# Sixteen-expert layer: rows sorted by expert through DRAM, one expert for each tile of 128 rows

### What is the reference?

```python
B_, T, D, I, E, TOP_K = 8, 512, 256, 128, 16, 2
def _mlp(x, wg, wu, wd):
    return (silu(x @ wg) * (x @ wu)) @ wd
s = sigmoid(h @ gate_w + gate_b)          # (8, 512, 16)
g, e = top_k(s, 2); g = g / g.sum(-1)     # two experts of each token
y = _mlp(h, shared_wg, shared_wu, shared_wd)
y += sum(g[..., c] * _mlp(h, experts_wg[e[..., c]], experts_wu[e[..., c]], experts_wd[e[..., c]]) for c in range(2))
out = x + h + y                           # x: the stage's other input, h: its normal input
```

### What does the change do?

The first block now also turns each tile of 128 tokens into rows (two float16 parts, then a destination and a gate: 258 words), ranks each row among those of its expert with a triangular product and a scan, and sends it twice with indirect transfers from GpSimd into that expert's region in DRAM: 64 such transfers of 128 rows, and 16 of padding rows. It runs the shared expert and the residual as well and keeps their sum in `XT`. The second block loads 80 tiles of 128 sorted rows (`MAXT`) in 20 groups of four, at rows that registers give, transposes them back, multiplies by the one expert of the tile, scales by the gate, and scatters 128 result rows of each tile with another indirect transfer. When all have landed it loads both results of every token, adds them and the kept sum, and stores. The loops over groups are written out. The removed lines are those of `moe_stage` above.

```diff
+def moe_stage(nc, XT, HT, gate_w, gate_b, swg, swu, swd, ewg, ewu, ewd, ident, out, rows_dram, found_dram):
+    TT=T//P; NT=NB*TT; RT=NT//2; REGION=NB*T+P; MAXT=2*NT+NE; ROW=D+2; DUMMY=2*NB*T
+    I32=mybir.dt.int32
...
+        tile_row=sb("tile_row",[1,MAXT],I32); tile_expert=sb("tile_expert",[1,MAXT],I32)
+        def base(b,half): return XT[:,half,b,:]
...
+            GS=2; groups=[[NE]]+[[GS*i+j for j in range(GS)] for i in range(NE//GS)]
...
+            xrow=sb1("xrow",[P,NT,ROW],I32); pad=sb1("pad",[P,NE,ROW],I32)
...
+                def scatter(r,c):
+                    for t in range(r*RT,(r+1)*RT):
+                        nc.gpsimd.indirect_dma_start(rows_dram[:,:],bass.IndirectOffsetOnAxis(row_of[:,c,t:t+1],0),xrow[:,t,:],None).then_inc(sent[c][r],16)
+                for c in range(2):
+                    for r in range(2):
+                        pool.wait_ge(row_lo,RT//2*(r+1))
+                        pool.wait_ge(addressed,r+1)
+                        pool.wait_ge(tagged,2*c+r+1)
+                        scatter(r,c)
+                pool.wait_ge(padded,4)
+                for e in range(NE):
+                    nc.gpsimd.indirect_dma_start(rows_dram[:,:],bass.IndirectOffsetOnAxis(pad_row[:,e:e+1],0),pad[:,e,:],None).then_inc(rest_sent,16)
+                for c in range(2):
+                    for r in range(2): pool.wait_ge(sent[c][r],16*RT)
+                pool.wait_ge(rest_sent,16*NE)
...
+                def to_logits(b):
...
+                    for k in range(2):
+                        last=nc.tensor.matmul(pl[0:NE,:],gw[:,k,:],HT[:,k,b,:],start=(k==0),stop=(k==1))
+                    last.then_inc(logits,1)
...
+                def turn_rows(q):
+                    if q: pe.wait_ge(row_lo,q)
+                    for i in range(2):
+                        b,j=divmod(2*q+i,TT)
+                        for k in range(2): last=nc.tensor.transpose(pr[:,i,k*P:(k+1)*P],HT[:,k,b,j*P:(j+1)*P],ident[:,:])
+                    last.then_inc(row_turned,1)
...
+                    pe.wait_ge(chosen,r+1)
...
+                    x=picked[:,:,:].rearrange("p t e -> p (t e)")
+                    nc.tensor.matmul(pc[:,0:RT*NE],before[:,:],x,start=True,stop=True,skip_group_check=True)
+                    nc.tensor.matmul(pc[:,RT*NE:2*RT*NE],all_ones[:,:],x,start=True,stop=True,skip_group_check=True).then_inc(counts,1)
...
+                def residual(b):
+                    if b: pe.wait_ge(kept[0],b); pe.wait_ge(kept[1],b)
+                    for tt in range(TT):
+                        for k in range(2):
+                            for s,src in enumerate((XT,HT)):
+                                nc.tensor.matmul(pa[:,tt//2,(tt%2)*D+k*P:(tt%2)*D+(k+1)*P],src[:,k,b,tt*P:(tt+1)*P],ident[:,:],start=(tt%2==0 and k==0 and s==0),stop=False,skip_group_check=True)
...
+                for b in range(NB):
+                    to_logits(b)
+                    if b: turn_rows(2*b); to_tokens(b-1)
+                    turn_rows(2*b+1)
+                    if b==NB//2+1: count(0)
+                to_tokens(NB-1)
+                upward(0)
+                count(1)
+                for b in range(NB):
+                    residual(b)
+                    downward(b)
+                    if b+1<NB: upward(b+1)
...
+                def high_rows(q):
+                    act.wait_ge(row_turned,q+1)
+                    nc.scalar.activation(row_parts(q,0,D),pr[:,:,:],ACT.Copy).then_inc(row_hi,1)
...
+                def low_rows(q):
+                    dve.wait_ge(row_hi,q+1)
+                    nc.vector.tensor_tensor(row_parts(q,D,2*D),pr[:,:,:],row_parts(q,0,D),ALU.subtract).then_inc(row_lo,1)
...
+                    done(nc.vector.tensor_copy(counted[:,:,1:RT+1],pc[:,RT*NE:2*RT*NE].rearrange("p (t e) -> p e t",e=NE))); after()
+                    done(nc.vector.tensor_tensor_scan(out=running[:,:,:].rearrange("p e t -> p (e t)"),data0=goes_on[:,:,:].rearrange("p e t -> p (e t)"),data1=counted[:,:,:].rearrange("p e t -> p (e t)"),initial=0.0,op0=ALU.mult,op1=ALU.add)); after()
+                    done(nc.vector.tensor_tensor(slot[:,:,:],pc[:,0:RT*NE].rearrange("p (t e) -> p t e",e=NE),running[:,:,0:RT].rearrange("p e t -> p t e"),ALU.add)); after()
...
+                def tag(r,c):
+                    if c: dve.wait_ge(sent[0][r],16*RT)
+                    t=slice(r*RT,(r+1)*RT)
+                    nc.vector.tensor_copy(xrow[:,t,D],dest[:,c,t])
+                    nc.vector.tensor_copy(xrow[:,t,D+1].bitcast(F32),gate[:,c,t]).then_inc(tagged,1)
...
+                for b in range(NB):
+                    dve.wait_ge(silu,b+1)
+                    if b: dve.wait_ge(hid_lo,b)
+                    nc.vector.tensor_tensor(tg[:,:],si[:,:],pu[:,:],ALU.mult).then_inc(product,1)
+                    dve.wait_ge(hid_hi,b+1)
+                    nc.vector.tensor_tensor(hid[:,1],tg[:,:],hid[:,0],ALU.subtract).then_inc(hid_lo,1)
+                    if b+1<NB: low_tokens(b+1)
+                    if 4+b<len(groups): low_weights(4+b)
+                    if b==1: tag(0,1)
+                    if b==3: tag(1,1)
+                    dve.wait_ge(acc_done,b+1)
+                    nc.vector.tensor_copy(base(b,1),pa[:,1,:]).then_inc(kept[1],1)
...
+            G=4; NG=MAXT//G; XB=4; YB=4
...
+            xt=sb2("xt",[P,XB,G,ROW],I32); xT=sb2("xT",[P,2,G,4,P],F16); si=sb2("silu",[P,2,512]); tg=sb2("tg",[P,2,512]); hid=sb2("hid",[P,2,2,512],F16)
+            yt=sb2("yt",[P,YB,G,D]); found=sb2("found",[P,2,2,TT,D]); ob=sb2("ob",[P,2,TT,D])
...
+            def _(sp):
+                for g in range(NG):
+                    if g>=XB: sp.wait_ge(scattered[g%XB],16*G*(g//XB))
+                    for i in range(G):
+                        r=sp.value_load(tile_row[0:1,g*G+i:g*G+i+1],min_val=0,max_val=NE*(REGION+P)-P)
+                        sp.dma_start(xt[:,g%XB,i],rows_dram[bass.ds(r,P),:]).then_inc(loaded[g%XB],16)
+                for i in range(XB): sp.wait_ge(scattered[i],16*MAXT//XB)
+                for b in range(NB):
+                    if b>=2: sp.wait_ge(paired,b-1)
+                    for c in range(2):
+                        at=c*NB*T+b*T
+                        sp.dma_start(found[:,b%2,c],found_dram[at:at+T,:].rearrange("(j q) d -> q j d",q=P)).then_inc(back[b%2],16)
+                    if b:
+                        sp.wait_ge(summed,b)
+                        sp.dma_start(out[b-1].rearrange("(j q) d -> q j d",q=P),ob[:,(b-1)%2]).then_inc(stored[(b-1)%2],16)
+                sp.wait_ge(summed,NB)
+                sp.dma_start(out[NB-1].rearrange("(j q) d -> q j d",q=P),ob[:,(NB-1)%2]).then_inc(stored[(NB-1)%2],16)
+                for i in range(2): sp.wait_ge(stored[i],8*NB)
...
+                for g in range(NG):
+                    for i in range(G):
+                        if i%2==0: pool.wait_ge(y_kept[i//2],g+1)
+                        nc.gpsimd.indirect_dma_start(found_dram[:,:],bass.IndirectOffsetOnAxis(words(g,U32)[:,i,D:D+1],0),yt[:,g%YB,i],None).then_inc(scattered[g%XB],16)
...
+                def turn(g):
+                    pe.wait_ge(loaded[g%XB],16*G*(g//XB+1))
+                    for i in range(G):
+                        if i%2==0 and g: pe.wait_ge(xt_kept[i//2],g)
+                        for k in range(4): last=nc.tensor.transpose(px[i//2][:,i%2,k],words(g,F16)[:,i,k*P:(k+1)*P],identh[:,:])
+                        if i%2==1: last.then_inc(turned,1)
...
+                    for i in range(G):
+                        e=pe.value_load(tile_expert[0:1,g*G+i:g*G+i+1],min_val=0,max_val=NE-1)
+                        for pp,w in ((ph,wgp),(pu,wup)):
                             n=0
                             for k in range(2):
                                 for wpart,xpart in ((0,0),(1,0),(0,1)):
...
+                                    last=nc.tensor.matmul(pp[g%2][:,i*P:(i+1)*P],w[:,wpart,k,bass.ds(e,1),:].rearrange("p a i -> p (a i)"),xT[:,g%2,i,2*xpart+k],start=(n==0 and i==0),stop=(n==5),skip_group_check=True); n+=1
...
+                        e=pe.value_load(tile_expert[0:1,g*G+i:g*G+i+1],min_val=0,max_val=NE-1)
+                        for n,(wpart,xpart) in enumerate(((0,0),(1,0),(0,1))):
+                            last=nc.tensor.matmul(pd[i//2][:,i%2],hid[:,g%2,xpart,i*P:(i+1)*P],wdp[:,wpart,bass.ds(e,1),:].rearrange("p a d -> p (a d)"),start=(n==0 and i%2==0),stop=(n==2),skip_group_check=True)
...
+                turn(0)
+                for g in range(NG):
+                    if g+1<NG: turn(g+1)
+                    upward(g)
+                    if g: downward(g-1)
+                downward(NG-1)
...
+                def keep_turned(g):
+                    act.wait_ge(turned,2*g+1)
+                    if g>=2: act.wait_ge(up_done,g-1)
+                    nc.scalar.activation(xT[:,g%2,0:2],px[0][:,:,:,:],ACT.Copy).then_inc(xt_kept[0],1)
+                def keep_out(g):
+                    act.wait_ge(down,2*g+1)
```

(182 more changed lines are left out.)

215 lines of the change are left out of this document (105 added, 110 removed).

### Where does the old version spend its time?

How to read it: one execution, slowest core, us unless ns; L and a number is a source line. 1 busy time by engine, 2 the same in 40 slices (tenths; PEclk the granted TensorE clock), 3 DMA queues, 4 the chain that set the end, 5 groups by cost and what they waited for, 6 DMA issues and landing times. The chain is left out here.

```text
span 4676.7 us, 143136 instructions
## 1 busy us (share of the span) xinstructions
PE 3805.7 (81%) x58332; PEld 2602.3 (56%) x58332; DVE 2325.0 (50%) x6314; ACT 1639.3 (35%) x5084; POOL 1247.0 (27%) x1602
## 2 busy tenths in 40 slices
PE   6565558888888865989849999999977873799898
PEld 4443257777777752546226666666656661455454
DVE  4459644444444445870257788877732222333333
ACT  0112223333333324760135555555533333222222
POOL 0011520010100102320025555555542333222222
PEclk9789855555555557996969999999965555899999
DMA  3011000000000002110010000000000001000000
GB/s 108 0 35 40 4 20 3 3 3 3 3 3 3 3 5 82 27 39 0 0 41 2 2 2 2 2 2 2 2 6 0 0 0 57 5 4 5 9 4 9
DMA packets 75797, 64.10 MB, mean 14 GB/s; under 512 B 47194, under 2 KB 68131, under 8 KB 74728
## 3 DMA queue, kind: packets, MB, share of 16 engines
q1 hardware_dynamic: 75368, 57.60, 4.1%
HBM read 52.15 MB, written 5.44 MB: 12 GB/s over the span
## 5 line engine op out<-in xcount | busy, mean ns | idle before, releaser
L638 PE MATMUL banks<-hp,whp 128*128 128x8 f16 x24576 | 741.6, 168 | 153.3 <-DVE hp L695 153.3
L638 PEld LDWEIGHTS banks<-hp,whp 128*128 128x128 f16 x24576 | 697.4, 104 | 234.6 <-DVE hp L695 233.7
L1527 PE MATMUL rnn_banks<-rnn_hp,rnn_whp 128*128 128x8 f16 x6144 | 286.1, 171 | 86.6 <-ACT rnn_hp L1539 18.6
L1527 PEld LDWEIGHTS rnn_banks<-rnn_hp,rnn_whp 128*128 128x128 f16 x6144 | 239.9, 106 | 165.2 <-ACT rnn_hp L1539 160.9
L661 ACT ACTIVATE ig<-banks 128x32 f32<-128x32 f32 x512 | 101.2, 198 | 609.5 <-PE banks L638 609.5
L1015 ACT ACTIVATE att_PH<-att_stp 128x1024 f16<-128x1024 f32 (+3 forms) x258 | 183.4, 711 | 374.2 <-PE att_stp L833 374.2
L690 DVE SCALAR_TENSOR_TENSOR carry<-ig 128x16 f32<-128x16 f32 x512 | 92.8, 181 | 426.9 <-ACT ig L661 426.9
L616 POOL COPY HT<-hist 128x128 f32 x64 | 21.3, 408 | 986.4 <-DVE hp L700 986.4
L1724 POOL TENSOR_TENSOR exp_hid<-exp_tg,exp_hid 128x512 f16<-128x512 f32 x136 | 157.4, 1157 | 473.1 <-ACT exp_hid L1773 473.1
L1789 DVE TENSOR_TENSOR exp_tu<-exp_silu,exp_hu 128x512 f32<-128x512 f32 x128 | 88.0, 687 | 375.0 <-PE exp_hu L1738 375.0
L1080 POOL TENSOR_TENSOR att_QK<-att_rot,att_QK 128x512 f16<-128x512 f32 x133 | 173.9, 1307 | 337.6 <-ACT att_QK L1007 337.6
(11 more groups left out here) (487 smaller groups left out, 8390.5 us busy)
## 6 DMA issues: line engine op xcount, KB each, us to landing
edge_cb<-cols_scratch SPq DMA_DIRECT2D x16, 512.0 KB, 3.5
gen_w<-in_L_cond_W_dram SPq DMA_DIRECT2D x2, 3072.0 KB
mod_xn<-in_x_dram SPq DMA_DIRECT2D x8, 512.0 KB
XT<-in_xT_dram SPq DMA_DIRECT2D x1, 4096.0 KB
out_dram<-exp_ob SPq DMA_DIRECT2D x8, 512.0 KB, 2.9
attw_st<-in_L_attn_w_qkvT_dram SPq DMA_DIRECT2D x6, 512.0 KB
sel_wst<-in_L_ffn_Wq_dram SPq DMA_DIRECT2D x40, 64.0 KB
sel_wst<-in_L_ffn_Wk_dram SPq DMA_DIRECT2D x40, 64.0 KB
```

The lines of the kernel that those rows point to most:

```text
L638: last=nc.tensor.matmul(out, whp[:,wpart,k,col:col+128], hp[:,k,hpart], start=False,stop=True,skip_group_check=True)
L1527: last=nc.tensor.matmul(pre(st,par)[:,u,j], whp[:,wpart,k,u*P:u*P+P], hp[:,k,hpart], start=False,stop=True,skip_group_check=True)
```

### What were the times without the change?

| what | value |
|---|---|
| time, median of 3 | 4675.96 us (4675.91 to 4676.17) |
| the profiled execution's own time | 4678.49 us |
| span of the profile | 4676.7 us |
| TensorE busy | 3805.7 us (81%) |
| VectorE busy | 2325.0 us (50%) |
| ScalarE busy | 1639.3 us (35%) |
| GpSimd busy | 1247.0 us (27%) |
| DMA moved | 64.10 MB |

### What was predicted before the run?

The prediction took TensorE to bound the old expert block. Its sum, 3873 + 170 (first block) + 190 (groups) + 85 (tail) and 10 (barriers, start), gave 4328 us; it predicted 4325 us, 4220 to 4480 holding 8 times in 10.

### What happened to the run time?

The kernel now needs 7.2% less time.

The kernel after took 4341.6 us (4340.9 to 4343.4) where the kernel before took 4676.1 us: a ratio of 0.9285, with an interval from 0.9269 to 0.9301. The profiled execution has a span of 4339.6 us.

A forecast was written before the change was run, and what follows sets the result against it.

The forecast's parts named there:

- the first step of the prediction: Second block: TensorE, busy 622 of 682 us, bounds it with 17 experts a token where three are needed; removal counts fully.
- First block: The first block gains the rows' transposes and the shared expert, about 9 us a batch: 122 us becomes 170.
- Indirect transfers: 160 new transfers from GpSimd in the last stage, overlapped, expected at 1.5 to 2 us each, hidden behind the rest.
- The case for a slower kernel: Over about 4.2 us of GpSimd per indirect transfer would pass 804 us; 5 us gives near 4820 us; slower chance 0.06.
- The groups of four tiles: Second block: products 5.4 us a group, 10.8 at lower clock; with register loads 8 to 11 us, about 190 for 20.
- start and barriers: An allowance of 10 us for barriers and start, added to the sum of the stage's other terms.
- The tail: After the last scatter: reads 8.4 MB, writes 4.2 MB, 123 us at 102 GB/s, taken as 85 us.

### Why was the prediction right, and where its terms were not?

The forecast was 4325 us, 4220 to 4480, and the kernel took 4341.6 us. The direction and the main cause were right. That the number came within 17 us was luck: two errors of opposite sign, 50 and 42 us, nearly cancelled.

**The main cause: 14 of 17 expert passes for each token are gone, and they lay on the path.** This was the first step of the prediction, and it was right. TensorE was busy for 621.6 of the 681.2 us of the old second block, at a granted clock of 0.96; it is busy for 172.1 us in the new one. With the kernel before, cut to 3 passes a batch and otherwise unchanged, the time was 4190.8 us, 485 us below the 4676.1 us of before: that is what the passes were worth. The change keeps 334 us of this and spends 151 us: 51 in the first block and 99 in the second block and its tail.

**First block, forecast 170 us from 3873 us on, measured 173.6 (to 4046.6 us): right in size, for a different reason.** The prediction added the rows' transposes and the shared expert, 9 us a batch, which would be 72 us for eight batches where its sum took 48, and it took the indirect transfers as hidden behind the rest. It is the other way round. GpSimd starts its transfers at 3922 us and starts the last of 80 at 4036.3 us: 100 us for 79 steps of 1.26 us, 10.6 us of waits for the destinations and gates that VectorE writes into the rows, and some transfers that took longer, up to 2.13 us. With two thirds of the shared expert's products left out the kernel took 4341.05 us, the same within the noise; with the 16 padding transfers made twice it took 4366.7 us, 25 us more.

**Indirect transfers, forecast 1.5 to 2 us each: measured 1.26 us.** The case for a slower kernel needed more than 4.2 us each (4.1 by its own terms), and no trace comes near. The Trainium skill says of GpSimd, in "Perfetto Trace Analysis", section "GPSIMD Engine Instruction", that its reported spans are unreliable and that one should take the spacing of starts. Here the trace agrees that the two differ: 0.96 us reported, 1.26 us from start to start, and it is the spacing that adds up: the 16 doubled transfers moved the end of the block by 21.7 us, 2 us of it a wait for the first 16 to land. The Trainium skill, in "DMA: Bandwidth & Descriptors", section "Anatomy of one DMA — SWDGE (gpsimd) path", gives a fit of 2.0 us and the bytes over 436 GB/s for such a transfer; for 128 KB that is an estimated 2.3 us, and the trace of the kernel after has a median of 2.4 us from issue to landing for the transfers of the second block.

**The groups of four tiles, forecast 8 to 11 us each and 190 us for all, with 10 for start and barriers: measured 11.2 us each and 249.6 us. This is the term that was mis-sized.** Of the 50 us too few, 35 are in the groups (11.2 us against 9.5) and 15 in the start and end of the block, where 28.4 us pass before the first scatter. The estimate took the products alone as 5.4 us a group at the higher clock; that was fair, even high, since 0.243 us for a product of 512 columns is the recorded length of a group, and from start to start it is 0.215 us. For register loads and stretches at the lower clock it allowed 4.1 us more, and it never followed a buffer round. Two limits stand close together there.

One is TensorE with its weights addressed through a register. Eight times a group its sequencer loads the expert of a tile, with 49.5 us of idle TensorE in all (110 gaps, 0.45 us on average), and the products after it are slower too: at the same granted clock of 1.00 six of 128 columns took 0.56 us with the register and 0.34 us with fixed addresses. With the experts from a fixed list TensorE was busy for 118.9 us of the block and not 172.1, at a granted clock of 0.75 against 0.78, so it is not the clock that did it. The idle and the busy part together are 103 us of TensorE's time, 5.1 us a group, more than the whole allowance.

The other is the loop of four tile buffers: last scatter of a group, 2.4 us to land, 4.0 us in which SyncE issues the four loads of the group four later, 2 to 4 us to land, turning, products, scaling, scatters; a turn takes about 23 us and advances by two groups. With a fifth buffer alone the kernel took 4330.8 us, with the fixed list alone (no register) 4310.8 us, and with both 4258.7 us, at 7.0 us a group. The 83 us of both against 11 and 31 us of each alone show that each limit hid the other. Once both are gone, a third is near: the last 20 scatters of that run followed each other at the pace of GpSimd, 5.2 us a group. With both edits TensorE's busy time was 112.7 us at a granted clock of 0.85, 6 us less than with the list alone, so little of the 83 us can be the higher clock.

**The tail, forecast 85 us: measured 43.4 us.** The prediction read its rate, 102 GB/s, from a stretch early in the kernel, and shortened the 123 us that this gives to 85 by judgement, since requests there waited for other work. That stretch had a DMA share of 0.40. The tail moved 289 GB/s at a share of 0.89. The early stretch left 60% of the DMA engines' time free, so its rate was no measure of what they can move; dividing it by its own share, 102 / 0.40 = 255 GB/s, would have given an estimate of 12.6 MB / 255 GB/s = 49 us.

So the groups were 50 us too short, the tail 42 us too long and the first block 4 us too short: 12 us between the forecast's sum of 4328 us and the span of 4339.6 us.

### What carries over to other kernels?

When the number of products falls far enough, the loop that hands out buffers can become the limit: add up one turn of it (landing, issue of the next loads, landing, use, release) and divide by the groups that it advances, beside the sum of the engine that was busy before. Where two limits stand within 10% of each other, an experiment on one alone says little; take both away together. Addresses from registers are to be priced with the products that use them, and not only by the idle time before them. A rate read from a stretch of loading is worth little without the DMA share beside it.

### What did the runs show of the hardware that was not expected?

- Weights addressed through a register made TensorE's part of the groups 103 us longer: 49.5 us of idle time before products (0.45 us on average, 0.8 at most), none with a fixed list, and a busy time of 172.1 us against 118.9. At a granted clock of 1.00 six products of 128 columns took 0.56 us with the register and 0.34 us without.
- Indirect transfers from GpSimd of 128 rows of 1 KB mostly follow each other every 1.26 us in both blocks, beside busy engines and other transfers: 960 ns is the median length in both, and one in the first block took 2.13 us.
- SyncE needed 1.1 us for each load of a tile at a row given by a register: 4.0 us until the fourth was issued.
- The tail moved 289 GB/s on one core, with rows of 1 KB.
- The granted clock was 0.96 in the dense block, 0.85 with three passes a batch, and 0.78 in the groups of tiles, where TensorE is idle for 31% of the time.
